# Rows fetched for places without a token: one shared row against one row per lane

## The diff under test

A place without a token fetches row 32 x lane of `xn_dram` (128 rows, one for each lane, 32 rows apart), where it fetched row 2048. To tell such a place from a token, the token numbers in `tok_id` skip 0: tokens 0 to 2047 are kept as -2048 to -1, tokens 2048 to 4095 as 1 to 2048. A constant `pad_row` is made once. The chain that makes `idx` has seven VectorE operations where it had four, one step of which (`step_s`, `step_g`) is a pair that does not wait for each other. The bytes, the number of gathers and all later stages are as they were.

```diff
+            half = TOKT // 2
+            nc.vector.tensor_scalar(tok_id[:, 0:half], pos_u[:, P:P + half], float(-HALF_TOK), None, ALU.add
                                     ).then_inc(consts16, 1)
+            nc.vector.tensor_scalar(tok_id[:, half:TOKT], pos_u[:, P + half:P + TOKT], float(1 - HALF_TOK), None,
+                                    ALU.add).then_inc(consts16, 1)
+
+            nc.vector.tensor_scalar(pad_row[:, :], pos_u[:, P:P + 1], float(TOKT), float(-HALF_TOK),
+                                    ALU.mult, ALU.add).then_inc(consts16, 1)
...
-                nc.vector.tensor_scalar(step_s, up_ps[:, 1:NT + 1], -0.5, float(HALF_TOK), ALU.mult, ALU.add
-                                        ).then_inc(idx_step, 1)
-                dve.wait_ge(idx_step, 3 * f + 1)
+                s0 = 6 * f
+                nc.vector.tensor_scalar(step_s, up_ps[:, 1:NT + 1], -0.5, None, ALU.mult).then_inc(idx_step, 1)
+                dve.wait_ge(idx_step, s0 + 1)
                 nc.vector.tensor_tensor(step_s, idx_ps[:, 0:NT], step_s, ALU.add).then_inc(idx_step, 1)
-                dve.wait_ge(idx_step, 3 * f + 2)
+                dve.wait_ge(idx_step, s0 + 2)
                 nc.vector.scalar_tensor_tensor(out=step_d, in0=up_ps[:, 0:NT], scalar=0.5, in1=step_s,
                                                op0=ALU.mult, op1=ALU.add).then_inc(idx_step, 1)
-                dve.wait_ge(idx_step, 3 * f + 3)
-                nc.vector.tensor_copy(idx[:, :], step_d).then_inc(idx_ready, 1)
+                dve.wait_ge(idx_step, s0 + 3)
+                nc.vector.tensor_scalar(step_s, step_d, 0.0, pad_row[:, 0:1], ALU.is_equal, ALU.mult
+                                        ).then_inc(idx_step, 1)
+                nc.vector.tensor_scalar(step_g, step_d, 0.0, float(HALF_TOK), ALU.is_le, ALU.add
+                                        ).then_inc(idx_step, 1)
+                dve.wait_ge(idx_step, s0 + 4)
+                nc.vector.tensor_tensor(step_s, step_s, step_d, ALU.add).then_inc(idx_step, 1)
+                dve.wait_ge(idx_step, s0 + 6)
+
+                nc.vector.scalar_tensor_tensor(out=idx[:, :], in0=step_g, scalar=-1.0, in1=step_s, op0=ALU.add,
+                                               op1=ALU.add).then_inc(idx_ready, 1)
```

More of the change, by code:

```diff
@@ L72, in macaron_kernel @@
         tok_id = sb("tok_id", [P, TOKT], F32)
+        pad_row = sb("pad_row", [P, 1], F32)
         stats = sb("stats", [P, TT, 6], F32)
@@ L132, in macaron_kernel @@
         step_d = part(NT)
+        step_g = part(NT)
         hi_half = part(SLOTS)
@@ L533, in positions @@
                 act_e.wait_ge(half_ready, f + 1)
-                act_e.wait_ge(consts16, 4)
+                act_e.wait_ge(consts16, 6)
                 for i in range(SLOTS):
@@ L695, in _ @@
             nc.vector.tensor_copy(iota_hi[:, :], hi_i[:, :]).then_inc(consts16, 1)
-            nc.vector.tensor_scalar(tok_id[:, :], pos_u[:, P:P + TOKT], float(-HALF_TOK), None, ALU.add
+            half = TOKT // 2
+            nc.vector.tensor_scalar(tok_id[:, 0:half], pos_u[:, P:P + half], float(-HALF_TOK), None, ALU.add
                                     ).then_inc(consts16, 1)
+            nc.vector.tensor_scalar(tok_id[:, half:TOKT], pos_u[:, P + half:P + TOKT], float(1 - HALF_TOK), None,
+                                    ALU.add).then_inc(consts16, 1)
+            nc.vector.tensor_scalar(pad_row[:, :], pos_u[:, P:P + 1], float(TOKT), float(-HALF_TOK),
+                                    ALU.mult, ALU.add).then_inc(consts16, 1)
             nc.vector.tensor_scalar(expert17[:, :], pos_u[:, P + TOKT:P + TOKT + E], float(1 << 17), None, ALU.mult
@@ L878, in positions @@
                 dve.wait_ge(lo_ready, f + 1)
-                dve.wait_ge(consts16, 4)
+                dve.wait_ge(consts16, 6)
                 for i in range(SLOTS):
```

## The program it belongs to

```python
def _L0_ffn_ref(hidden_states, ...):
    h = hidden_states.reshape(-1, h_dim)                       # 4096 x 256
    shared = (silu(h @ shared_gate_w.T) * (h @ shared_up_w.T)) @ shared_down_w.T
    shared = sigmoid(h @ shared_expert_gate_w.T) * shared
    probs = softmax(h @ router_w.T)
    top_vals, top_idx = lax.top_k(probs, 8)
    top_vals = top_vals / sum(top_vals)
    comb = zeros((T, 64)).at[arange(T)[:, None], top_idx].add(top_vals)
    for each expert e:                                         # 64, inner size 64
        g, u = split(h @ gate_up_proj[e].T, 2)
        acc = acc + (silu(g) * u) @ down_proj[e].T * comb[:, e]
    return acc + shared

x = x + 0.5 * ffn(layernorm(x))
x = x + attn(layernorm(x))
x = x + 0.5 * ffn(layernorm(x))
```

## Baseline

| what | value |
|---|---|
| median of 3 runs | 2065.52 us |
| profiled execution, its own time | 2063.97 us |
| its span in the trace | 2061.9 us |
| TensorE busy | 1374.2 us (67%) |
| GpSimd busy | 1122.3 us (54%) |
| VectorE busy | 1066.2 us (52%) |
| mean granted TensorE clock | 0.818 of full |
| DMA queue of GpSimd (gathers), share of 16 engines | 29.3% |

### One profiled run, no edit

How to read it: one execution, slowest core, us unless ns; L and a number is a source line. 1 busy time by engine, 2 the same in 40 slices (tenths; PEclk the granted TensorE clock), 3 DMA queues, 4 the chain that set the end, 5 groups by cost and what they waited for, 6 DMA issues and landing times. The chain is left out here.

```text
span 2061.9 us, 30801 instructions
## 1 busy us (share of the span) xinstructions
PE 1374.2 (67%) x8000; PEld 1040.8 (50%) x8001; DVE 1066.2 (52%) x3298; ACT 673.4 (33%) x1345; POOL 1122.3 (54%) x1203
## 2 busy tenths in 40 slices
PE   6868799999988024677777657899999984000000
PEld 5733588888876012334444522788888873000000
DVE  5889444444432455567757689344444432333333
ACT  3449344444432011233333268344444431000000
POOL 1100577777762677777500000777777753777776
PEclk8769899999998556788899679899999997555555
DMA  6600366666688333333200710566776685344433
GB/s 240 164 11 1 105 204 204 204 204 204 205 160 128 110 104 99 112 110 111 78 11 11 234 32 5 165 205 198 205 203 203 203 159 118 115 115 125 116 116 112
DMA packets 152783, 278.97 MB, mean 135 GB/s; under 512 B 21958, under 2 KB 112265, under 8 KB 151436
## 3 DMA queue, kind: packets, MB, share of 16 engines
q0 software_dynamic: 55296, 151.07, 29.3%
q1 hardware_dynamic: 97420, 127.17, 19.2%
HBM read 181.68 MB, written 96.47 MB: 135 GB/s over the span
## 5 line engine op out<-in xcount | busy, mean ns | idle before, releaser
L454 POOL DMA_INDIRECT work<-xn_dram,idx x640 | 605.1, 945 | 637.8 <-DVE idx L903 390.6
L467 POOL DMA_INDIRECT wd<-y_dram,pos_u x512 | 500.4, 977 | 208.9 <-issue 136.2
L955 DVE SCALAR_TENSOR_TENSOR x<-wd,w,x 128x256 f32<-128x256 f32 x512 | 237.0, 481 | 264.7 <-DMA wd<-y_dram,pos_u 264.6
L1321 PE MATMUL bank<-wd,work 64*128 x1280 | 326.3, 396 | 3.8 <-issue 1.9
L1302 PE MATMUL bank<-wgu,work 128*128 x2560 | 323.6, 281 | 2.4 <-DVE work L908 2.0
L1302 PEld LDWEIGHTS bank<-wgu,work 128*128 128x128 f32 x2560 | 309.6, 198 | 3.9 <-issue 3.7
L1321 PEld LDWEIGHTS bank<-wd,work 64*128 64x128 f32 x1280 | 230.9, 190 | 60.8 <-issue 31.4
L915 DVE SCALAR_TENSOR_TENSOR work<-work,bank 128x256 f32<-128x256 f32 x160 | 67.4, 421 | 362.0 <-ACT work L552 362.0
L1283 PE MATMUL bank<-ident,work 128*128 128x128 f32 x1280 | 169.5, 276 | 42.8 <-DMA work<-xn_dram,idx 42.8
L923 DVE COPY work<-bank 128x512 f32<-128x512 f32 x160 | 110.7, 692 | 149.5 <-PE bank L1321 149.5
L1283 PEld LDWEIGHTS bank<-ident,work 128*128 128x128 f32 x1280 | 147.7, 143 | 45.2 <-issue 45.2
(11 more groups left out here) (162 smaller groups left out, 1370.2 us busy)
## 6 DMA issues: line engine op xcount, KB each, us to landing
y_dram<-work SPq DMA_DIRECT2D x160, 512.0 KB, 3.3
wgu<-in_gate_up SPq DMA_DIRECT2D x8, 2048.0 KB, 9.7
work<-xn_dram,idx POOLq DMA_INDIRECT x640, 3.8
xn_dram<-work SPq DMA_DIRECT2D x16, 512.0 KB, 3.4
wd<-in_down SPq DMA_DIRECT2D x4, 2048.0 KB, 23.6
wd<-y_dram,pos_u POOLq DMA_INDIRECT x512, 2.8
result<-x SPq DMA_DIRECT2D x8, 512.0 KB, 3.5
x<-in_x SPq DMA_DIRECT2D x1, 3072.0 KB, 12.8
```

The source lines that it names most:

```text
L454: nc.gpsimd.indirect_dma_start(out=xg[t % RING], out_offset=None, in_=xn_dram, in_offset=bass.IndirectOffsetOnAxis(ap=idx[:, t:t + 1], axis=0)
L467: nc.gpsimd.indirect_dma_start(out=yb[i % YR], out_offset=None, in_=y_dram, in_offset=bass.IndirectOffsetOnAxis(ap=pos_u[:, at_col:at_col ...
L955: nc.vector.scalar_tensor_tensor(out=x[:, t, :], in0=yb[i % YR], scalar=w8[:, w:w + 1], in1=x[:, t, :], op0=ALU.mult, op1=ALU.add).then_in ...
L1321: i = nc.tensor.matmul(y_ps[t // 2][:, (t % 2) * H:(t % 2 + 1) * H], aT[par][0:I, t * P:(t + 1) * P], wd2[:, :, bass.ds(e, P)], start=True ...
```

## On the chip

Faster: a run takes 2.2% less time than it did.

The changed kernel takes 2020.19 us, the median of 4 runs (2018.17 to 2023.09), where the kernel before took 2065.84 us beside it (4 runs, 2062.33 to 2066.81). The ratio is 0.9784, with a 95% interval of 0.9768 to 0.9799. The profiled execution took 2019.35 us, with a span of 2017.3 us.

The account below looks back on a forecast made before the run. TensorE was taken to set the pace for most of an expert stage and the gathers at its end. The sum was 2065.5 - 30.5 (stage ends) + 3.0 (added VectorE steps) = 2038 us, range 2029 to 2057 us.

Parts of the forecast that it names:

- The direction: Whole kernel: the change makes it faster, chance 0.88; the same 0.06, slower 0.06.
- the mechanism: Gathers of tiles wholly without tokens: all 128 lanes read the same row, so landing takes 9.4 us, not 4.0 us.
- The place and the path: Ends of both expert stages: TensorE waits for gathers there, and combine and the attention begin only after the last block's store.
- nothing is won where places without a token share a tile with real ones: Experts' own last tiles, part-filled: TensorE is the limit there, so the change gains nothing.
- The size of the gain: Ends of the two expert stages: 19.7 and 10.8 us lost at 5.14 us a block, so 30.5 us come back.
- The three added VectorE steps: Chain ahead of each stage's first gather: three more steps of about 0.5 us, twice, cost 3.0 us.
- The rival: Empty tiles' rows 32 KB apart collide as one row does: nothing comes back, 2068.5 us; slower was given 0.06.

## Afterwards

### Why the prediction was wrong, and what the cause is

The kernel went from 2065.84 to 2020.19 us, 45.65 us less; I had predicted 2038 us, 27.5 us less. The direction was right; the size was not, and the mechanism was right only in part.

The main cause of the gain: at the end of each expert stage the kernel before gathered tiles that hold no token, every gather in flight read the same 1 KB row, and these gathers landed after 9.4 us instead of 3.8. TensorE ran out of tiles: it waited 14.7 us for gathers at the end of the first stage, and between the waits its granted clock fell, to 0.66 from 603 to 613 us, where it was full after. With the change the gathers land in time, and the ends of the two stages are 25.8 and 16.9 us shorter, 42.7 us together. With the old row put back and all else of the change kept, the kernel took 2064.58 us, 1.0008 of the kernel before (0.9998 to 1.0017), so the gain comes from the choice of row and from nothing else in the change.

**The place and the path were right.** The prediction said that TensorE sets the pace through most of a stage, that the gathers set it at the end, and that nothing hides this because the next stage begins when the last block is stored. After the change every block but the last takes about 5.14 us up to the end. One part of this step missed: I had said that nothing is won where places without a token share a tile with real ones. Three block intervals in the middle of the second stage, before its wholly empty tiles, became 1.7 us shorter together; that this came from such tiles is likely and not shown.

**The size of the gain was wrong; this is the step that failed.** The prediction said "11 blocks in 76.2 us" and "9 blocks in 57.1 us", and put 5.14 us on each, for a loss of 19.7 + 10.8 = 30.5 us. From the copy at 591.13 us to the one at 667.34 us there are 10 intervals, and from 1669.72 to 1726.77 us there are 8: I had counted the copies that I read and not the steps between them, and each miscount took 5.14 us off the gain, 10.3 us in all. The last interval of a stage has no tiles of a next block to transpose in it and takes only 4.27 us in the kernel after; that is another 2 x 0.87 = 1.7 us. 30.5 + 10.3 + 1.7 = 42.5 us, against 42.7 measured.

**The three added VectorE steps were priced well enough.** I had said 3.0 us for the two stages. The trace shows 1.23 us for each, because two of the four new operations take 0.39 and 0.32 us and overlap. By whole executions the price is 1.7 us, between -0.4 and 3.5.

**Of the last 4.4 us most are placed, but not all.** Between the spans of the two traces there are 44.6 us, and the stage ends less the longer chain make 40.2. About 1.7 us are the three intervals in the middle of the second stage. About 1.0 us is the last product of the first stage, whose eight matmuls took 2.59 us where they had taken 3.54 at a lower granted clock. The stretch with the attention, where the remainder lies, varies by more than that from run to run.

**The mechanism was right only in part.** The prediction put the delay down to all 128 lanes of one gather reading the same row. That alone costs little: with a new row for each tile, still shared by its 128 lanes, the gathers landed after 3.9 us, the ends of the stages took 50.4 and 41.5 us against the change's 50.4 and 40.2, and the kernel took 2027.85 us in one run; with just two neighbouring rows taken in turn it took 2021.40 us. The delay needs gathers in flight together that draw on the same place in memory.

**The rival had a point.** The prediction's strongest way to the other side was that rows 32 KB apart could collide as one row does. For the 128 rows of the change they do not: rows next to each other, one per lane, gave 2019.90 us, the same as the change's. But with few rows the distance seems to decide. With one row for each tile the kernel took 2027.85 us at 1 KB apart and 2051.15 us at 32 KB; with sixteen rows shared by the lanes it took 2017.69 us at 1 KB and 2044.80 us at 32 KB, one run each. So the limit does not seem to be the single row but something that a few rows 32 KB apart share more than rows 1 KB apart do. In both pairs the rows at 32 KB also lay, at the end of a stage, in the first half of the tensor and those at 1 KB from row 2048 on; that the half alone is slow is ruled out by the 128 neighbouring rows from row 0 on, but few rows 1 KB apart were not tried there. The Trainium skill, "DMA: Bandwidth & Descriptors", section "Latency and other measured facts", tells of a loss that looks alike, in plain copies whose rows lie 2 MiB or more apart, cured by 4 KiB of padding, and calls aliasing of memory channels an inference. The runs here show a loss at a much smaller distance, for a few rows read at once, and none of them shows whether it has the same cause; what the shared place is, and why 128 rows at the same distance are spared, was not tried and stays open.

### What to carry to other kernels

Padding that is fetched costs more than its bytes when all of it points at one address: give it different rows, close together, and look at the landing time of the padded gathers and at whether the stores beside them slow down. Two neighbouring rows in turn did nearly as well here as 128 in the kernel's time, though not in the time of the DMA engines. When a loss is read from marks in a trace, take the number of steps between the marks, one less than the marks, and look at the last step by itself.

### What the runs showed of the hardware that I had not expected

A wait that starves TensorE costs more than the wait. The waits of TensorE in the kernel before, from 591 to 670 us (us in total, times, longest):

```profile
PE bank L1283 <- DMA work<-xn_dram,idx: 14.7, 7, 2.5
PE bank L1321 <- ACT work L557: 0.9, 1, 0.9
```

The wait of 0.9 us is there in the kernel after too, so 14.7 us of waits are new, while the stage end lost 25.8 us. The other 11 us are not waits. They show in rows of 10 us each (window, PE busy and its matmuls, PEld, DVE, ACT, POOL, granted clock, DMA share, GB/s), these three of the kernel before above all:

```profile
600.00:610.00 10.00, 7.98 (x34) 6.65 (x35) 2.22 (x4) 1.87 (x4) 4.13 (x5) 0.68 1.01 121
...
630.00:640.00 10.00, 7.50 (x34) 5.84 (x33) 2.23 (x4) 2.17 (x4) 4.99 (x6) 0.72 1.03 121
...
660.00:670.00 10.00, 9.09 (x38) 7.49 (x38) 2.22 (x4) 2.16 (x4) 0.00 (x0) 0.67 0.28 100
```

The granted clock of the eight such rows from 590 to 670 us is 1.00, 0.68, 0.98, 1.00, 0.72, 0.94, 0.91 and 0.67. What is missing from full in them adds up to 1.10 x 10 = 11.0 us; that is my estimate of what the clock took, and an upper one, since TensorE also waited in part of that time. How it looks when no wait is in the way is seen from 603 to 613 us, first in the kernel before, then after:

```profile
603.00:613.00 10.00, 10.00 (x44) 8.44 (x44) 2.83 (x5) 2.79 (x6) 4.72 (x5) 0.66 1.02 123
```

```profile
603.00:613.00 10.00, 10.00 (x72) 8.65 (x71) 4.18 (x8) 4.07 (x9) 7.42 (x8) 1.00 0.68 210
```

TensorE is busy for all 10.00 us in both, but it gets through 44 matmuls before and 72 after. The granted clock was 0.66 on average in the first, a mix of its two levels of 1.2 and 2.4 GHz, and full in the second. Before it fell, TensorE had waited 1.52 and 2.35 us for gathers. The wait list alone would have priced the gain of this stage at 14.7 us.

Gathers of the same size, 128 rows of 1 KB each, can take the DMA engines very different times. In the kernel before, the GpSimd queue moved 2.71 MB in 40 us at the end of a stage and took 84.3% of the engines' time for it; with a row for each lane, the gathers from 585 to 625 us moved more in a smaller share:

```profile
q0 software_dynamic: 1536, 4.20, 33.6%
```

That is 4.20 MB in 40 us for 33.6% of the time, which makes a byte from the shared row about 3.9 times as dear (84.3 / 2.71 against 33.6 / 4.20).
